# A graph attention kernel whose opening is written out anew: loads in pieces, first scores after two projections, two groups side by side

## The chip, the cores and the metric

One core of a Trainium2 chip runs the program. The metric is the device time of one execution in microseconds, as the median of several runs. The core's engines run side by side, each through its own list of instructions in order: TensorE (PE: matrix products and transposes into PSUM), VectorE (DVE), ScalarE (ACT: functions and copies), GpSimd (POOL) and SyncE (SP: issues all DMAs). An engine that must wait for another waits on a semaphore, and all that is behind the waiting instruction on that engine waits too.

## The reference

x is 64 graphs of 128 nodes with 384 features; adj is 64 weight matrices of 128 x 128, zero where there is no edge. Two graph blocks follow each other, each with a residual sum and a normalisation:

```
q, k, v = x @ Wq + bq, x @ Wk + bk, x @ Wv + bv          # 12 heads of 32
s = q k^T / sqrt(32) + beta * adj, and -9e15 where adj is 0
x = layernorm(x + softmax(s) v)
h = x
for l in 0, 1:                                           # second block, two layers
    u = (h (h Wl^T)^T) * triu(adj) + (h (h Wr^T)^T) * triu(adj, 1)^T
    e = exp(u / sqrt(384)) * adj
    h = relu(norm((e / sum e) @ (h Wlin^T + b_lin)) * a + b)
x = layernorm(x + h)
```

## The kernel before

The 64 graphs are 16 groups of four; a group has 512 columns (4 x 128 nodes). Each product of features with weights is taken as three matmuls (`split_product`): each operand is split into a high part in a short format and the remainder (hi and lo, "split"), and hi hi, hi lo and lo hi are summed over three pieces of 128 features, so that one product has nine matmuls.

Work is cut into units; each engine has a list of units and for each unit its own part of it. For a group g the units are:

- P (3): ScalarE copies x^T to xT_hi, GpSimd subtracts for xT_lo. x^T is loaded into cs, which the second block uses later.
- A (6): q and k of 128 features each; nine matmuls of 512 columns, then ScalarE adds the bias into qkT. B (4): V of one graph, nine matmuls of 384 columns, then VectorE adds the bias. The last A is also where VectorE makes the mask (`make_bias`).
- K (3): the scores of four heads into four PSUM banks. S (12, one a head): VectorE scales, masks and takes the row's maximum. Q: ScalarE's four exponentials of a head. T: TensorE transposes them, ScalarE copies them to prT. V (3): probabilities times V. O (3): ScalarE copies the result, TensorE transposes it back, VectorE divides by the sums, GpSimd adds x (xn).
- X: the normalisation (VectorE, and GpSimd for a power). D (3): the transposes of its result, split into hT_hi and hT_lo.
- For layers 0 and 1: N (6): left and right products with the node features, nine matmuls of 512 columns, split by ScalarE and VectorE in two PSUM banks in turn. H (4): the linear product, nine matmuls of 384 columns. U (2), M, E: the pair scores, their triangles (R makes them on GpSimd), exponential. C (4): the weighted sum. After layer 0, Y normalises and W (3) transposes, applies scale and relu and splits again (ScalarE, VectorE, GpSimd in a row); after layer 1, F ends the group. G (6): the split of one second-layer weight.

A steady turn i of the loop does the attention and layer 0 of group i, layer 1 of group i - 1 (beside the attention) and the projections P, A, B of group i + 1 (beside layer 0). Four lists give the order: `steady_tensor`, `steady_scalar`, `steady_vector`, and `steady` for GpSimd and SP. The two turns ahead of the loop take the list `first()` for all engines: turn -1 has P, A, B of group 0 with G 0 to 5 between them, and turn 0 the attention and layer 0 of group 0 with the projections of group 1 after the attention. The loop runs turns 1 to 14; `last()` gives turns 15 and 16.

Ahead of the lists, SP issues x^T as one transfer, then Wq, Wk and Wv whole, the small tables, the first two second-layer weights and x (L419 to L439); VectorE splits Wq, Wk and Wv one after another (L826 to L831). The second-layer weights go through two stages in turn, hl and cs (`w1_stage`), each load waiting for the split of the one before it in its stage, and the x^T of group 1 waits for all six (L372). In the first product TensorE waits for the whole of xT_lo and of the weight; the first scores wait for all ten projections of the group:

```
if c == 0:
    eng.wait_ge(qk_sb, (g + 1) * (2 * DC))
    eng.wait_ge(v_sb, (g + 1) * GB)
```

Of the kernel before, what the change touches and what calls it, by code (L numbers as in the profile page):

```python
# [38 lines left out]
def first():  # L39

    return [
# [23 lines left out]
    ]  # L65


def steady():

    return [  # L70
# [22 lines left out]
    ]  # L93


def last():

    return [
# [21 lines left out]
    ]  # L120


def steady_tensor():

    return [
# [52 lines left out]
def graph_blocks(nc, xT_d, xn_d, adj_d, adjT_d, wq_d, wk_d, wv_d, bq_d, bk_d, bv_d, beta_d,  # L178
                 wl_d, wr_d, wlin_d, blin_d, lna_col_d, lnb_col_d, lna_d, lnb_d, out_d):
    with ExitStack() as ctx:  # L180
# [146 lines left out]
        def some(value):  # L327

            return not isinstance(value, int) or value > 0
# [710 lines left out]
```

## Time and profile before

| What | Value |
|---|---|
| Median of 3 runs | 1544.83 us (1542.13 to 1549.58) |
| The profiled execution's own time | 1545.84 us |
| Its span | 1544.1 us, 30035 instructions |
| TensorE (PE) busy | 1445.7 us, 94% |
| VectorE (DVE), ScalarE (ACT), GpSimd (POOL) busy | 1098.0, 757.2, 286.8 us |
| HBM | 52.44 MB read, 25.17 MB written |
| Group L559, bias copies of q and k (ScalarE, 128 x 512) | 96 of them, mean 687 ns |
| Group L567, exponentials | 768 of them, mean 391 ns |
| Group L841, N and A matmuls of 512 columns | mean 402 to 422 ns each, pipelined |

Busy times of TensorE are those of pipelined instructions: one matmul is still busy when the next has begun, so that the distance of two starts is less than a duration, and stretches are better read from start to start. "PEclk" is the mean granted clock of a stretch, 1.00 at 2.4 GHz and 0.50 at 1.2 GHz. In the page's forty slices of the span TensorE is at nine tenths or more from the fourth to the thirty-seventh, with six and seven tenths in the first two.

### The profile page before, as it was taken

The page shows a single profiled execution, that of the slowest core. Times are in us where ns is not written, and L with a number is a line of the kernel's source. Part 1 is how long each engine was busy: PE and PEld are TensorE (multiplying, and loading weights), DVE is VectorE, ACT ScalarE, POOL GpSimd, SP SyncE. Part 2 cuts the span into 40 slices and gives each one's busy share as a digit, 9 for nine tenths or more (in the row PEclk, how much of TensorE's full clock was granted, in tenths as well). Part 3 has the DMA queues.
Part 4 walks back from the last instruction along what each step waited for, and adds up shares of the span by engine and source line. Part 5 has one row for each costly group of instructions (what it writes and reads, how often), then busy time and mean ns, then how long its engine had stood idle before and what let it go on. Part 6 is the DMA issues. An engine that isn't in the chain of part 4 may idle for free.

```text
span 1544.1 us, 30035 instructions
## 1 busy us (share of the span) xinstructions
PE 1445.7 (94%) x10144; PEld 1222.5 (79%) x10144; DVE 1098.0 (71%) x2380; ACT 757.2 (49%) x2401; POOL 286.8 (19%) x255
## 2 busy tenths in 40 slices
PE   6699999999999999999999999999999999999874
PEld 5487888888788888878888887888888888887663
DVE  4537777777677786777777676877867687776855
ACT  1725537283553727356372744628264462826421
POOL 4201212121121212112121211211121121111110
PEclk9699999999999999999999999999999999999987
DMA  7010020100202010020201002020100202010010
GB/s 218 22 48 22 28 90 27 68 20 27 88 27 88 27 68 20 27 88 27 88 27 68 20 27 88 27 88 27 54 35 27 88 27 88 20 53 22 29 62 21
DMA packets 27339, 77.95 MB, mean 50 GB/s; under 512 B 2736, under 2 KB 15024, under 8 KB 27312
## 3 DMA queue, kind: packets, MB, share of 16 engines
q1 hardware_dynamic: 27312, 77.61, 14.7%
q8 instruction: 15, 0.25, 0.1%
q14 instruction: 12, 0.10, 0.0%
HBM read 52.44 MB, written 25.17 MB: 50 GB/s over the span
## 4 chain that ended last, share of the span: by engine, by line
PE 78%; DVE 7%; issue 5%; POOL 5%; ACT 2%; DMA 1%; SPq 1%; POOLq 0%; ACTq 0%; DVEq 0%
PE bank_n L841 39%; PE bank_s L841 11%; PE bank_u L973 9%; PE bank_n L983 5%; PE bank_s L892 5%; PE bank_o L905 3%; POOL hT_lo L520 2%; PE bank_s L885 2%; DVE xn L700 2%; POOL xn L497 1%; DVE hT_hi L764 1%; PE bank_o L913 1%; ACT pr L567 1%; POOL rs L504 1%; PE bank_s L925 1%
## 5 line engine op out<-in xcount | busy, mean ns | idle before, releaser
L567 ACT ACTIVATE pr<-pr,nmax 128x128 f32<-128x128 f32 x768 | 297.1, 391 | 68.4 <-DVE nmax L671 68.4
L841 PE MATMUL bank_n<-hT_hi,w_hi 128*128 128x512 f32 x576 | 242.8, 422 | 18.5 <-POOL hT_lo L520 16.8
L711 DVE TENSOR_TENSOR nT_lo<-bank_n,nT_hi 128x512 fp32r<-128x512 f32 x192 | 132.6, 691 | 165.8 <-ACT nT_hi L597 164.9
L841 PE MATMUL bank_n<-hT_hi,w_lo 128*128 128x512 f32 x576 | 232.8, 404 | 0.0
L841 PE MATMUL bank_n<-hT_lo,w_hi 128*128 128x512 f32 x576 | 232.4, 403 | 0.0
L597 ACT ACTIVATE nT_hi<-bank_n 128x512 fp32r<-128x512 f32 x192 | 114.3, 595 | 203.7 <-PE bank_n L841 202.4
L666 DVE SCALAR_TENSOR_TENSOR pr<-bank_s,bias 128x512 f32<-128x512 f32 x192 | 131.3, 684 | 60.7 <-PE bank_s L885 28.2
L841 PEld LDWEIGHTS bank_n<-hT_hi,w_hi 128*128 128x128 f32 x576 | 111.6, 194 | 54.2 <-POOL hT_lo L520 20.1
L567 ACT ACTIVATION_READ_ACCUMULATOR pr<-pr,nmax 128x1 f32 x768 | 145.8, 190 | 0.0
L671 DVE TENSOR_REDUCE nmax<-pr 128x4 f32<-128x512 f32 x192 | 131.8, 686 | 6.6
L841 PE MATMUL bank_n<-w_hi,hT_hi 128*128 128x384 f32 x384 | 133.6, 348 | 0.0
L841 PEld LDWEIGHTS bank_n<-hT_hi,w_lo 128*128 128x128 f32 x576 | 111.2, 193 | 27.4
L841 PEld LDWEIGHTS bank_n<-hT_lo,w_hi 128*128 128x128 f32 x576 | 112.3, 195 | 23.4
L841 PE MATMUL bank_s<-xT_hi,w_hi 128*128 128x512 f32 x288 | 120.2, 417 | 11.1 <-POOL xT_lo L489 11.1
L841 PE MATMUL bank_n<-w_hi,hT_lo 128*128 128x384 f32 x384 | 130.0, 339 | 0.0
L841 PE MATMUL bank_n<-w_lo,hT_hi 128*128 128x384 f32 x384 | 129.9, 338 | 0.0
L601 ACT ACTIVATE uc<-uc 128x256 f32<-128x256 f32 x64 | 26.6, 416 | 200.0 <-DVE uc L731 200.0
L892 PE MATMUL bank_s<-ident,pr 128*128 128x128 f32 x768 | 112.1, 283 | 10.8 <-ACT pr L567 10.7
L497 POOL TENSOR_TENSOR xn<-xn,oT 128x512 f32<-128x512 f32 x48 | 62.0, 1293 | 315.7 <-DVE oT L680 315.7
L841 PE MATMUL bank_s<-xT_lo,w_hi 128*128 128x512 f32 x288 | 115.9, 403 | 0.0
L841 PE MATMUL bank_s<-xT_hi,w_lo 128*128 128x512 f32 x288 | 115.8, 402 | 0.0
L559 ACT ACTIVATE qkT<-bank_s,bqk 128x512 f32<-128x512 f32 x96 | 66.0, 687 | 100.3 <-PE bank_s L841 98.3
(103 smaller groups left out, 3115.3 us busy)
## 6 DMA issues: line engine op xcount, KB each, us to landing
cs<-xT_in SPq DMA_DIRECT2D x16, 768.0 KB, 4.3
xn<-xn_in SPq DMA_DIRECT2D x16, 768.0 KB, 4.3
out_dram<-xn SPq DMA_DIRECT2D x16, 768.0 KB, 5.4
pr<-out_dram SPq DMA_DIRECT2D x16, 768.0 KB, 4.3
out_dram<-cs SPq DMA_DIRECT2D x16, 768.0 KB, 4.4
adj<-adj_in SPq DMA_DIRECT2D x16, 256.0 KB, 4.1
adjT<-adjT_in SPq DMA_DIRECT2D x16, 256.0 KB, 3.0
hl<-wq_in SPq DMA_DIRECT2D x1, 576.0 KB, 5.6
```

Source lines behind the costliest of these rows:

```text
L497: eng.tensor_tensor(xn[:, :, cols], xn[:, :, cols], att.rearrange("p (b e) -> p b e", b=GB), ALU.add).then_inc(res0_ok, 1)
L559: eng.activation(qkT[:, c, side, :], s_banks[i % 2][:, :], ACT.Identity, bias=bqk[:, side, c:c + 1]).then_inc(qk_sb, 1)
L567: last = eng.activation(pr[:, q % 3, b, :], pr[:, q % 3, b, :], ACT.Exp, bias=nmax[:, q % 3, b:b + 1], accum_out=rsum[:, c, b, j:j + 1])
L597: eng.activation(nT_hi[:, m, side, :], n_banks[k % 2][:, :], ACT.Copy).then_inc(n_hi_ok, 1)
L666: eng.scalar_tensor_tensor(out=pr[:, q % 3, :, :], in0=s_banks[q % HPC][:, :].rearrange("p (b n) -> p b n", b=GB), scalar=float(1.0 / np.s ...
L671: eng.tensor_reduce(nmax[:, q % 3, :], pr[:, q % 3, :, :], AX.X, ALU.max, negate=True).then_inc(nmax_ok, 1)
L711: eng.tensor_tensor(nT_lo[:, m, side, :], n_banks[k % 2][:, :], nT_hi[:, m, side, :].bitcast(F32), ALU.subtract).then_inc(n_lo_ok, 1)
L841: last = eng.matmul(out, a(c), b(c), start=(c == 0 and n == 0), stop=(c == DC - 1 and n == 2))
L892: last = eng.transpose(s_banks[q % HPC][:, b * N:(b + 1) * N], pr[:, q % 3, b, :], ident[:, :])
L905: last = eng.matmul(bank_o[b * HD:(b + 1) * HD, j * N:(j + 1) * N], v[:, b, c * HPC + j, :], prT[:, j, b, :], start=True, stop=True)
L973: last = eng.matmul(bank_u[:, (b % 2) * 2 * N:(b % 2 + 1) * 2 * N], x[:, m, rows], y[:, m, :, rows], start=(m == 0 and n == 0), stop=(m == ...
L983: eng.matmul(n_banks[b % 2][:, 0:D + 1], uc[:, b, :], hl[:, b, :], start=True, stop=True).then_inc(c_mm, 1)
```

## The change

The lists `first`, `steady`, `last` become three times four: an opening, a middle and a closing list for TensorE, ScalarE, VectorE and for GpSimd with SP. The middle lists are the steady lists as they were; the opening has every unit of groups 0 and 1 up to group 1's W, and P, A, B of group 2, and stands in place of turns -1, 0 and 1. The loop runs turns 2 to 14.

- **Loads and first splits.** x^T of group 0 and Wq come in three pieces each, in turn, then Wk whole, the q and k biases, adj, beta, Wv, bv, two second-layer weights, adjT, and after Wv's split x and the rest. ScalarE makes the high parts of x^T, Wq and Wk piece by piece, VectorE the remainders, then the mask. Wv's split is a unit of its own, Z, on VectorE and GpSimd, staged in xn.
- **First products.** A0 and A1 wait piece by piece; K0 of group 0 waits for them alone. A of groups 0 and 1 uses the two n banks; V of groups 0 and 1 uses other banks (`v_bank`).
- **Side by side.** Group 0's A2 to A5 and B stand in its own attention, and group 1's P, A, B there too; group 1's attention stands beside group 0's layer 0; group 0's layer 1 follows by itself.
- **Second-layer weights.** All but the second go through hl; each load waits for the split before it; x^T of group 1 waits for two splits. N and H of group 0 wait for their own weight alone, and VectorE's H of group 0 waits for all six splits, since it writes hl.

The new opening list of TensorE up to the layers, and the core of the rest of the diff:

```diff
-def first():
+def opening_tensor():
+        (0, ("A", 0)), (0, ("A", 1)), (0, ("K", 0)), (0, ("A", 2)), (0, ("B", 0)), (0, ("T", 0)), (0, ("A", 3)),
+        (0, ("T", 1)), (0, ("T", 2)), (0, ("B", 1)), (0, ("T", 3)), (0, ("B", 2)), (0, ("K", 1)), (0, ("B", 3)),
+        (0, ("A", 4)), (0, ("T", 4)), (0, ("V", 0)), (0, ("A", 5)), (0, ("T", 5)), (0, ("O", 0)), (0, ("T", 6)),
+        (0, ("T", 7)), (0, ("V", 1)), (0, ("K", 2)), (0, ("O", 1)), (1, ("A", 0)), (1, ("A", 1)), (0, ("T", 8)),
+        (1, ("A", 2)), (0, ("T", 9)), (0, ("T", 10)), (0, ("T", 11)), (1, ("A", 3)), (0, ("V", 2)), (1, ("B", 0)),
+        (0, ("O", 2)), (1, ("B", 1)), (1, ("A", 4)), (1, ("B", 2)), (1, ("A", 5)), (0, ("D", 0)), (0, ("D", 1)),
+        (0, ("D", 2)), (1, ("B", 3)), (1, ("K", 0)), (0, ("N", 0, 0)), (0, ("N", 0, 1)), (1, ("T", 0)),
...
+        (0, ("U", 0, 1)), (0, ("H", 0, 2)), (0, ("H", 0, 3)), (1, ("T", 8)), (1, ("V", 1)), (0, ("C", 0, 0)),
+        (0, ("C", 0, 1)), (1, ("O", 1)), (0, ("C", 0, 2)), (1, ("T", 9)), (1, ("T", 10)), (0, ("C", 0, 3)),
+        (1, ("T", 11)), (1, ("V", 2)), (1, ("O", 2)), (0, ("W", 0)), (0, ("W", 1)), (0, ("W", 2)), (0, ("N", 1, 0)),
...
+def opening_scalar():
...
+        (0, ("Q", 6)), (0, ("O", 0)), (0, ("Q", 7)), (1, ("P", 0)), (1, ("P", 1)), (0, ("T", 4)), (0, ("T", 5)),
+        (0, ("T", 6)), (0, ("T", 7)), (0, ("A", 4)), (0, ("A", 5)), (1, ("P", 2)), (0, ("O", 1)), (0, ("Q", 8)),
...
+        (0, ("C", 0, 0)), (1, ("Q", 11)), (0, ("C", 0, 1)), (0, ("C", 0, 2)), (1, ("T", 8)), (0, ("C", 0, 3)),
+        (1, ("T", 9)), (1, ("T", 10)), (1, ("T", 11)), (1, ("O", 2)), (0, ("W", 0)), (0, ("W", 1)), (0, ("W", 2)),
...
+            for g, u in opening:
+                unit(u, g)
+            with eng.Fori(2, G - 1) as i:
...
                 if isinstance(g, int) and g == 1:
-                    eng.wait_ge(w1_lo_done, 3 * L)
+                    eng.wait_ge(w1_lo_done, 2)
...
+            for c in range(DC):
+                eng.dma_start(x_in[:, c * T:(c + 1) * T], xT_d[0][:, c, :]).then_inc(ld_x0[c], 16)
+                eng.dma_start(w0_stage[0][:, c, :], w0_src[0][:, c, :]).then_inc(ld_wq[c], 16)
+            eng.dma_start(w0_stage[1], w0_src[1]).then_inc(ld_wk, 16)
...
+            load_w1(0)
+            load_w1(1)
+            load_adjT(0)
+            eng.wait_ge(wv_lo_done, 1)
+            load_xn(0)
...
+                    eng.wait_ge(ld_xT, g * 16)
+                    eng.wait_ge(v_mm, g * GB)
+                    eng.wait_ge(qk_mm, g * (2 * DC))
...
+                    if isinstance(h, int) and h == 0:
+                        eng.wait_ge(w1_lo_done, 3 * L)
+                        eng.wait_ge(ld_w1, 6 * 16)
...
                 elif u[0] == "K":
                     c = u[1]
-                    if c == 0:
+                    if isinstance(g, int) and g == 0:
+                        eng.wait_ge(qk_sb, 2 * c + 2)
+                    elif c == 0:
                         eng.wait_ge(qk_sb, (g + 1) * (2 * DC))
                         eng.wait_ge(v_sb, (g + 1) * GB)
```

## Rows read from the trace of the kernel before

**Rows 1.** Stages: length, busy (count) of PE, PEld, DVE, ACT, POOL, PEclk, DMA, GB/s

```profile
11.10:39.50 28.40, 23.54 (x91) 19.62 (x91) 14.24 (x14) 4.14 (x6) 12.51 (x5) 0.94 0.63 189
39.50:80.80 41.30, 26.25 (x252) 18.87 (x253) 20.87 (x36) 27.92 (x114) 8.77 (x6) 0.60 0.06 20
80.80:92.50 11.70, 11.70 (x51) 9.44 (x49) 6.57 (x21) 3.53 (x6) 3.49 (x4) 0.82 0.25 91
92.50:131.30 38.80, 37.94 (x202) 33.19 (x201) 18.98 (x40) 10.48 (x18) 3.14 (x3) 1.00 0.11 34
131.30:172.30 41.00, 39.85 (x385) 33.78 (x386) 30.50 (x52) 32.56 (x124) 8.36 (x7) 1.00 0.08 30
131.30:222.00 90.70, 88.41 (x638) 75.01 (x638) 69.31 (x150) 47.09 (x150) 17.24 (x16) 1.00 0.15 52
```

**Rows 2.** TensorE's waits, 0 to 222 us: total, times, longest

```profile
PE bank_s L841 <- POOL xT_lo L489: 11.1, 1, 11.1
PE bank_s L892 <- ACT pr L567: 10.7, 12, 4.2
PE bank_s L841 <- DVE v L654: 4.0, 1, 4.0
```

**Rows 3.** Timeline of the opening: start, duration, engine, operation, idle before

```profile
0.82 0.41 SPq L377 DMA_DIRECT2D cs<-xT_in  x1
...
5.39 1.67 ACT L549 ACTIVATE xT_hi<-cs 128x512 fp32r<-128x512 f32 x3 [3.29 <-DMA cs<-xT_in]
...
8.30 1.58 DVE L830 TENSOR_TENSOR w_lo<-hl,w_hi 128x1152 fp32r<-128x1152 f32 x1
...
15.97 0.63 PE L841 MATMUL bank_s<-xT_hi,w_lo 128*128 128x512 f32 x1
...
16.40 0.52 PE L841 MATMUL bank_s<-xT_hi,w_hi 128*128 128x512 f32 x1
...
39.50 1.17 PE L885 MATMUL bank_s<-qkT 32*128 32x128 f32 x32 [0.84 <-ACT qkT L559]
```

**Rows 4.** DMA, 0 to 12 us: forty slices; one issue, size, us to landing

```profile
GB/s 0 0 0 0 0 0 225 82 410 287 369 512 369 297 384 353 312 384 346 321 335 375 343 333 384 379 379 364 399 401 399 382 367 275 133 131 123 77 128 77
...
qkT<-wk_in SPq DMA_DIRECT2D x1, 576.0 KB, 6.1
```

**Rows 5.** Chain of waits, 0 to 140 us: start, duration, what

```profile
11.42 8.05 DMA hl<-wl_in
19.57 1.36 DVE w_hi L645
21.00 2.54 POOL w_lo L483
23.56 4.00 DMA hl<-wlin_in
...
43.14 6.26 ACT pr L567 x32
...
90.54 2.10 PE bank_s L841 x9
92.64 14.29 PE bank_n L841 x63
106.92 1.59 PE bank_s L841 x9
...
111.69 2.15 PE bank_u L973 x18
...
117.58 1.29 PE bank_n L983 x4
```

**Rows 6.** TensorE's waits, 1425 to 1544 us

```profile
PE bank_u L994 <- DVE cs L749: 4.1, 1, 4.1
PE bank_n L841 <- POOL hT_lo L520: 3.9, 1, 3.9
```

More of the change, by code:

```diff
@@ L36, with opening_vector, opening_others, middle_tensor @@
 LN_EPS, L1_EPS, SUM_EPS = 1e-5, 1e-3, 1e-10
-def first():
+def opening_tensor():
     return [
[23 rows of a table removed]
[21 rows of a table added]
     ]
-def steady():
+def opening_scalar():
     return [
[22 rows of a table removed]
[20 rows of a table added]
     ]
-def last():
+def opening_vector():
     return [
[21 rows of a table removed]
-    ]
-def steady_tensor():
[24 rows of a table added]
+    ]
+def opening_others():
+    return [
[7 rows of a table added]
+    ]
+def middle_tensor():
     return [
@@ L174, in steady_vector, with middle_others, closing_tensor, closing_scalar @@
         (1, ("B", 2)), (1, ("B", 3)), (0, ("W", 2)),
+    ]
+def middle_others():
+    return [
[4 rows of a table added]
+    ]
+def closing_tensor():
+    return [
[13 rows of a table added]
+    ]
+def closing_scalar():
+    return [
[12 rows of a table added]
+    ]
+def closing_vector():
+    return [
[18 rows of a table added]
+    ]
+def closing_others():
+    return [
[4 rows of a table added]
     ]
@@ L251, in graph_blocks @@
         ld_w1 = sem("ld_w1")
-        ld_w0s = [sem(f"ld_w0s{i}") for i in range(3)]
+        ld_bqk = sem("ld_bqk")
+        ld_wq = [sem(f"ld_wq{c}") for c in range(DC)]
+        ld_wk = sem("ld_wk")
+        ld_wv = sem("ld_wv")
+        ld_x0 = [sem(f"ld_x0{c}") for c in range(DC)]
+        wv_hi_done = sem("wv_hi_done")
+        wv_lo_done = sem("wv_lo_done")
         ld_w1s = [sem(f"ld_w1s{i}") for i in range(3 * L)]
@@ L325, in graph_blocks, with v_bank @@
         out_ok = sem("out_ok")
+        def v_bank(g, b):
+            if isinstance(g, int) and g < 2:
+                return ((bank_u, bank_o), (bank_s0, bank_s1))[g][b % 2]
+            return s_banks[2 + b % 2]
         def some(value):
@@ L349, in graph_blocks, with over_turns @@
             "p (c n) -> p c n", c=DC)
-        w0_stage = [hl[:, 0:DC, 0:D], wk_stage, pr_flat[:, 0:DC * D].rearrange("p (c n) -> p c n", c=DC)]
-        w1_stage = [hl[:, 0:DC, 0:D], cs[:, 0:DC, 0:D]]
+        w0_stage = [hl[:, 0:DC, 0:D], wk_stage, xn[:, 0:DC, :]]
+        w1_stage = [hl[:, 0:DC, 0:D] if i != 1 else cs[:, 0:DC, 0:D] for i in range(3 * L)]
         w1_src = [w[l].rearrange("(c p) n -> p c n", p=P) for l in range(L) for w in (wl_d, wr_d, wlin_d)]
-        def over_turns(eng, unit, middle):
-            for i in (-1, 0):
-                for shift, u in first():
-                    if i + shift == 0 or (i + shift == 1 and u[0] != "G"):
-                        unit(u, i + shift)
-            with eng.Fori(1, G - 1) as i:
+        def over_turns(eng, unit, opening, middle, closing):
+            for g, u in opening:
+                unit(u, g)
+            with eng.Fori(2, G - 1) as i:
                 for shift, u in middle:
                     unit(u, i + shift)
-            for i in (G - 1, G):
-                for shift, u in last():
-                    if i + shift < G:
-                        unit(u, i + shift)
+            for shift, u in closing:
+                unit(u, G - 1 + shift)
         @block.sync
@@ L372, in load_xT @@
                 if isinstance(g, int) and g == 1:
-                    eng.wait_ge(w1_lo_done, 3 * L)
-                elif some(n := (g - 1) * DC):
-                    eng.wait_ge(yT_mm, n)
+                    eng.wait_ge(w1_lo_done, 2)
+                else:
+                    eng.wait_ge(yT_mm, (g - 1) * DC)
                     alone(eng)
@@ L406, in load_x1 @@
                 alone(eng)
-                if isinstance(h, int) and h == G - 1:
+                if isinstance(h, int) and h in (0, G - 1):
                     eng.wait_ge(h1_lo_ok, (h + 1) * DC)
@@ L433, in _ @@
             eng.dma_start(lnb_c[:, :], lnb_col_d).then_inc(ld_w1, 16)
[L434 to L439 removed]
             def unit(u, g):
                 if u[0] == "G":
[L443 to L449 removed]
+                    if u[1] >= 2:
+                        load_w1(u[1])
+                elif u == ("I", "xT"):
                     load_xT(g)
@@ L553, in unit @@
                     c, side = divmod(i, 2)
+                    early = isinstance(g, int) and g < 2
                     if isinstance(g, int) and g == 0:
-                        eng.wait_ge(ld_w0, 4 * 16)
+                        eng.wait_ge(ld_bqk, 2 * 16)
                     eng.wait_ge(qk_mm, g * (2 * DC) + i + 1)
-                    if some(n := g * DC):
+                    if isinstance(g, int) and g == 1:
+                        eng.wait_ge(s_mm, c + 1)
+                    elif some(n := g * DC):
                         eng.wait_ge(s_mm, n)
-                    eng.activation(qkT[:, c, side, :], s_banks[i % 2][:, :], ACT.Identity,
+                    eng.activation(qkT[:, c, side, :], (n_banks if early else s_banks)[i % 2][:, :], ACT.Identity,
                                    bias=bqk[:, side, c:c + 1]).then_inc(qk_sb, 1)
@@ L618, in unit @@
                     eng.wait_ge(yT_mm, h * DC + c + 1)
-                    eng.wait_ge(pt_mm, (h + 1) * NQ)
+                    eng.wait_ge(pt_mm, 2 * NQ if isinstance(h, int) and h == 0 else (h + 1) * NQ)
                     if some(n := h * GB):
@@ L623, in unit @@
                                    scale=lna_c[:, c:c + 1]).then_inc(h1_ok, 1)
-            over_turns(eng, unit, steady_scalar())
+            for c in range(DC):
+                eng.wait_ge(ld_x0[c], 16)
+                eng.activation(xT_hi[:, c, :], x_in[:, c * T:(c + 1) * T], ACT.Copy).then_inc(xT_hi_ok, 1)
+                eng.wait_ge(ld_wq[c], 16)
+                eng.activation(w0_hi[:, 0, c, :], w0_stage[0][:, c, :], ACT.Copy).then_inc(w0_hi_done, 1)
+            eng.wait_ge(ld_wk, 16)
+            for c in range(DC):
+                eng.activation(w0_hi[:, 1, c, :], w0_stage[1][:, c, :], ACT.Copy).then_inc(w0_hi_done, 1)
+            over_turns(eng, unit, opening_scalar(), middle_scalar(), closing_scalar())
         @block.vector
@@ L644, in unit @@
                     eng.wait_ge(ld_w1s[i], 16)
-                    eng.tensor_copy(w1_hi[:, i // 3, i % 3, :, :], w1_stage[i % 2]).then_inc(w1_hi_done, 1)
+                    eng.tensor_copy(w1_hi[:, i // 3, i % 3, :, :], w1_stage[i]).then_inc(w1_hi_done, 1)
+                elif u[0] == "Z":
+                    eng.wait_ge(ld_wv, 16)
+                    eng.tensor_copy(w0_hi[:, 2, :, :], w0_stage[2]).then_inc(wv_hi_done, 1)
                 elif u == ("A", 2 * DC - 1):
-                    make_bias(g)
+                    if some(g):
+                        make_bias(g)
                 elif u[0] == "B":
@@ L661, in unit @@
                         eng.wait_ge(pt_mm, n)
-                    if q < 3:
-                        if some(n := g * DC):
-                            eng.wait_ge(h1_lo_ok, n)
+                    if q < 3 and not (isinstance(g, int) and g < 2):
+                        eng.wait_ge(h1_lo_ok, g * DC)
                     eng.wait_ge(bias_ok, g + 1)
@@ L686, in unit @@
                 elif u == ("X", 0):
-                    if isinstance(g, int) and g == 0:
-                        eng.wait_ge(ld_w1, 6 * 16)
                     stats0(g, DC - 1)
@@ L847, in unit @@
                     m, side = divmod(u[1], 2)
+                    early = isinstance(g, int) and g < 2
                     if isinstance(g, int) and g == 0:
-                        eng.wait_ge(w0_lo_done, side + 1)
-                    if u[1] == 0:
-                        eng.wait_ge(xT_lo_ok, (g + 1) * DC)
-                    if u[1] < 2:
-                        if some(n := g * NQ):
-                            eng.wait_ge(pt_sb, n - HPC + 1 + u[1])
-                    else:
-                        eng.wait_ge(qk_sb, g * (2 * DC) + u[1] - 1)
+                        if u[1] >= 2:
+                            eng.wait_ge(qk_sb, u[1] - 1)
+                    else:
+                        if u[1] == 0:
+                            eng.wait_ge(xT_lo_ok, (g + 1) * DC)
+                        if early:
+                            eng.wait_ge(qk_sb, g * (2 * DC) + u[1] - 1)
+                        elif u[1] < 2:
+                            eng.wait_ge(pt_sb, g * NQ - HPC + 1 + u[1])
+                        else:
+                            eng.wait_ge(qk_sb, g * (2 * DC) + u[1] - 1)
@@ L857, in unit, with first_parts @@
+                    def first_parts(c):
+                        eng.wait_ge(xT_lo_ok, c + 1)
+                        eng.wait_ge(w0_lo_done, side * DC + c + 1)
                     cols = slice(m * P, (m + 1) * P)
-                    split_product(s_banks[u[1] % 2][:, :],
+                    split_product((n_banks if early else s_banks)[u[1] % 2][:, :],
                                   lambda c: w0_hi[:, side, c, cols], lambda c: w0_lo[:, side, c, cols],
-                                  lambda c: xT_hi[:, c, :], lambda c: xT_lo[:, c, :]).then_inc(qk_mm, 1)
+                                  lambda c: xT_hi[:, c, :], lambda c: xT_lo[:, c, :],
+                                  first_parts if isinstance(g, int) and g == 0 and u[1] < 2 else None).then_inc(qk_mm, 1)
@@ L861, in unit @@
                 elif u[0] == "B":
                     b = u[1]
-                    if b < 2:
-                        if some(n := g * DC):
-                            eng.wait_ge(x1T_lo_ok, n)
-                    else:
-                        eng.wait_ge(v_sb, g * GB + b - 1)
-                    if isinstance(g, int) and g == 0:
-                        eng.wait_ge(w0_lo_done, 3)
+                    if b >= 2:
+                        eng.wait_ge(v_sb, g * GB + b - 1)
+                    elif isinstance(g, int) and g == 0:
+                        eng.wait_ge(wv_lo_done, 1)
+                    elif isinstance(g, int) and g == 1:
+                        eng.wait_ge(pt_sb, NQ)
+                    else:
+                        eng.wait_ge(x1T_lo_ok, g * DC)
@@ L900, in unit @@
                         eng.wait_ge(att_ok, n)
-                        if c == 0:
+                        if c == 0 and not (isinstance(g, int) and g == 1):
                             eng.wait_ge(h1_ok, n)
@@ L952, in unit @@
                         eng.wait_ge(hl_sb, h * (GB * L) + GB * l + b - 1)
+                    if isinstance(h, int) and h == 0:
+                        eng.wait_ge(w1_lo_done, 3 * l + 3)
                     rows = slice(b * N, (b + 1) * N)
@@ L988, in unit @@
                     elif c == 1:
-                        eng.wait_ge(x1T_lo_ok, (h + 1) * DC)
+                        if isinstance(h, int) and h == 0:
+                            eng.wait_ge(att_ok, 2 * DC)
+                        else:
+                            eng.wait_ge(x1T_lo_ok, (h + 1) * DC)
                     else:
```

87 lines of the change are left out of this document (47 added, 40 removed), and 175 rows, old and new, of the table MASKED.

## The prediction, made before the changed kernel ran

> **What bounds the kernel now.** The stage table first [rows 1]. In the loop TensorE is the bound: in the turn from 131.3 to 222.0 it is busy for 88.41 of 90.7 us at a granted clock of 1.00, so that opening and end alone can give time back. The opening is another matter. From 39.5 to 80.8 runs the first group's attention by itself: TensorE is busy for 26.25 of 41.3 us, at a granted clock of 0.60 (much of it at 1.2 GHz), and what it does there would last 14 us at 2.4 GHz (below). Before that lie 39.5 us for ten projections. The waits of TensorE say why [rows 2]: 11.1 us until the first split of x^T is there, 10.7 us in twelve waits for exponentials, 4.0 us for one copy of V. The chain names what is behind the last [rows 5]: the load of a second-layer weight (8.05 us) and of the next one (4.00 us); VectorE's casts of them (1.36 us) stand in its queue ahead of the copies of V, of the bias and of the first scores. TensorE's work in the first 92.5 us is ten projections, the attention and four more products, 19.0 + 14.0 + 8.4 us at full speed (durations in step 2): half of the time goes elsewhere.
>
> **What is not changed.** The loop's lists keep their order on every engine, and the new closing lists are the old order sorted by engine. The loop makes 13 turns instead of 14, since group 1 is now written out in the opening. The wait on qk_mm that each P gains has long been met. I count 0 for all this; the load of group 1's x^T, which waited for all six splits, now waits for two.
>
> **Step 1: to the first scores.** Before, x^T is issued at 0.82 and landed when ScalarE starts at 5.39; Wq is split by 9.88, and GpSimd ends x^T's split at about 11.0, the first matmul's release [rows 2, 3]. After, x^T and Wq come in three pieces each. While the queue was full it moved 287 to 512 GB/s, mostly 340 to 400 [rows 4]; at 380 a piece of x (256 KB) takes 0.7 us and one of Wq (192 KB) 0.5, so the six land at about 4.0, 4.5, 5.2, 5.7, 6.4 and 6.9. ScalarE's copy of 512 columns is 1.67/3 = 0.56 us [rows 3]; of 384 columns the trace shows none: between 0.42 (by columns) and 0.56; I take 0.45. VectorE's subtraction is 1.58 us for 1152 columns at most, so 0.7 for 512 and 0.5 for 384. The chain: x piece 3 lands 6.4, copied 7.0, subtracted 7.65, Wq's last remainder 8.2. The first product's three thirds start at 5.8, 7.0 and 8.2; its matmuls step by 0.43 us as the old first ones did up to 16.40 [rows 3], so it ends at 9.5. Wk is issued seventh, near 3.6, behind the same bytes as before, when it landed 6.1 us after 3.13: at 9.2 [rows 4]; three copies and subtractions let the second product run from 10.2 to 14.0. Copy with bias, 0.7: **first scores at 15.2**, where they stood at 39.50 [rows 3]. Below that: 1.9 us less if the clock rises before the second product. Above: if the pieces moved at the 77 to 133 GB/s of the last slices of [rows 4], 1376 KB take 10 us or more in place of 3.6: 7 us later. I stay by the row of the same queue with 192 to 576 KB transfers in it.
>
> The Trainium skill, "DMA: Bandwidth & Descriptors", section "Bandwidth", speaks against small pieces: "Batch DMAs to ≥1 MiB for ≥75% of peak", with a fixed part of about 2.0 us for each. By its fit, an estimate, six pieces paid one after another take some 15 us, the first scores come 9 us later and the kernel ends at 1534. The row above does not bear it out: transfers of less than 1 MiB follow each other at 287 GB/s and more.
>
> **Step 2: first attention with the other projections in it.** From the first scores to the transposes D of group 0, TensorE now has ten 512-column products (group 0's A2 to A5, group 1's A0 to A5), seven of V, and the attention. A product is 2.10 us, a V product 1.59 [rows 5]: 21.0 + 11.1. The attention by itself: in the stretch 131.3 to 172.3 TensorE is busy for 39.85 us [rows 1], and beside the attention that holds one second layer: 6 x 2.10 + 4 x 1.59 + 2 x 2.15 + 2 x 1.29 = 25.8 [rows 5]. It leaves 14.0. Together 46.1 us. Can the others follow? ScalarE was busy for 27.92 us in the old first attention [rows 1], a head of exponentials being 6.26/4 = 1.57 [rows 5]; ten bias copies of 0.69 (the page's group L559) make it 35 of some 50. But it works in order, and I walked its list by these durations. TensorE stands still where scores wait for four copied heads (1.5 us before K1) and where V1 and K2 stand behind Q7, two P and four T of ScalarE (3.5 us). GpSimd's last P ends just before group 1's A0. That is 15.2 + 46.1 + 5 = 66; the walk, instruction by instruction, has **D at 65**, which I take. D, the last V product, a wait of 1.0 for its copy and group 1's K0 give the first left/right product N at 70.0; before it was at 92.5 [rows 5]. Gain so far 22.5 us. And at that point group 1's four V products, A4, A5 and K0 are done, which before were still to come: 6.4 + 4.2 + 1.1 = 11.7.
>
> The six second-layer weights now go, but for the second, through one stage, hl: load 4.00, cast 1.36, GpSimd's subtraction 2.54 [rows 5], 7.9 us a round at least. The new wait on SP for Wv's split (about 17 us) holds x of group 0, six small loads and the next weights; the first sum that needs x comes at 38. The last round's cast stands behind S7 of group 1, near 93, so its subtraction ends near 96, and VectorE's first H must wait for it, with M, H and S8 behind it: 1 to 2 us, counted below. Nothing in the old trace bounds this from above but a round's own 7.9.
>
> **Step 3: second attention beside the first layer.** Work: layer one with W is 37.94 less the B and A in that stretch, 6.4 and 4.2, so 27.4 [rows 1]; attention without K0 12.9; together 40.3. My walk gives 50.9 (70.0 to 120.9). The stalls: K1 for copied heads 1.1; C behind H's copy, the late splits and E about 1.9; V2 behind Q11, two C and four T on ScalarE 2.1; W, which comes 2 us late as only V2 and O2 lie between it and C3; and W to the second layer's first product, 3.8, with nothing between. The old end has the last two without cover at 4.1 and 3.9 [rows 6]. **10.6 us lost.** Between nothing and 16 (double the first three).
>
> **Step 4: the rest.** Second layer of group 0, then D and first layer of group 1, with group 2's projections: the same products as before. 2 us for VectorE's X0 and X1 between the N copies. The old stretch had (38.80 - 37.94) + (90.70 - 88.41) = 3.1 us of idle [rows 1], most of it the last K0 and N waits; those I take as gone.
>
> **Clock.** My walk has 2.4 GHz from the first scores on. The old clock fell in the first attention and after the 4.0 us wait, and on restart the first 5.3 us (11.1 to 16.40) ran at 0.43 in place of 2.10/9 = 0.23 a matmul: 2.4 us lost each time. I count one such restart at W to N and one more in step 2: 5 us.
>
> **Sum.** -22.5 - 11.7 - 3.1 + 10.6 + 2 + 5 = -19.7. The profiled execution took 1545.84 (span 1544.1 and 1.7 around it): 1526.1. It lies 1.0 above the median of the runs, 1544.83, so **1525**.
>
> **Rivals.**
> 1. My walk makes the stalls too long, waits overlapping more than it has them, and the clock holds: 4 (step 2), 7 (step 3) and 3 (clock) less, **1511**. For: in 131.3 to 172.3 products and attention share TensorE with 1.15 us idle. Against: W to N has no work in it. Chance 0.13.
> 2. ScalarE's order eats half: bias copies and x copies stand between the exponentials in both attentions, and each delays the next head. Ten of 0.69 and three of 0.56 are 8.6 us in the first, the new stalls behind C and E some 3.4 in the second: **1537**. For: the old chain runs through ScalarE's exponentials all along the attention. Chance 0.15.
> 3. The small pieces load slowly: +7, **1532**. Chance 0.06.
> 4. Slower: the clock stays at 1.2 GHz from the first scores to D. Then 46.1 us of work are 46.1 x 0.43/0.235 = 84: +38, less 4 of stalls and 3 already counted, so -19.7 + 31 = +11: **1556**. It decides from 24 us of work (44 us of time) at half clock. For: granted 0.60 in the old first attention. Against: there nothing lay beside it; with products beside it 131.3 to 172.3 shows 1.00, and the old projections raised the clock in 5.3 us. Chance 0.06.
>
> **Chances.** Forecast, stalls and clock between half and double: 1517 to 1533, 0.60. About 0.5% (7.7 us) is what a measurement of this kernel can tell from no change, so faster means below 1537: 0.60 + 0.13 + 0.06 + half of rival 2, 0.87. Same: the other half, 0.08. Slower: 0.05. Range 1510 to 1539, which leaves out rival 4, the upper part of rival 2 and gains above 35 us.
>
> **What would show it.** First K0 at 15 (step 1: 13 to 17; 22 would be rival 3); D of group 0 near 65 and granted clock near 1.00 from 20 to 65 (0.5 to 0.6 is rival 4); first N at 70; a TensorE wait of about 4 us for hT_lo near 117 to 121; group 2's first scores near 202 with the clock's 5 us, where they stood at 222; turns of 90.6 from there on. If that point comes at 222 or later, or the turns change, the prediction is wrong, and its reasons with it.

## The result, and the profile after

The changed kernel takes **1521.26 us** (median of 4 runs, 1519.60 to 1525.24); the kernel before took 1544.75 beside it (4 runs). The ratio is 0.9848, 95% interval 0.9817 to 0.9879: 23.5 us less, where 19.7 were forecast. The profiled execution is the slowest of the four, 1525.24 us with a span of 1523.5; against the profiled execution of before, from which the forecast was made, the gain is 20.6 us. One of the ten executions of the kernel in experiment 4 took 2388.80 us at a granted clock of 0.56 and is left out of its median.

Where it was won is seen at one point that both kernels pass with the same work ahead of them: group 2's first scores. They stood at 221.96 us and stand at 199.71. All that follows took 1322.1 us before and takes 1323.8 now. The opening won 22.2 us, and the rest gave 1.7 back.

The stages of the changed kernel, by the points that the prediction named: first matmul to first scores; to the transposes D of group 0; to its first N; to its second layer; to group 2's first scores; and three turns (columns as in [rows 1]):

```profile
5.54:16.98 11.44, 9.03 (x18) 5.27 (x19) 5.76 (x10) 4.92 (x9) 1.43 (x1) 1.00 0.86 301
16.98:68.24 51.26, 48.41 (x406) 40.88 (x406) 31.45 (x62) 33.39 (x123) 20.95 (x14) 0.97 0.27 87
68.24:73.19 4.95, 4.17 (x55) 3.76 (x53) 4.83 (x8) 2.15 (x4) 2.53 (x1) 1.00 0.07 10
73.19:122.37 49.18, 41.13 (x370) 34.30 (x366) 35.96 (x74) 34.47 (x126) 9.98 (x8) 0.97 0.18 60
122.37:199.71 77.34, 75.47 (x382) 64.79 (x382) 49.06 (x110) 21.40 (x39) 13.46 (x13) 0.98 0.17 59
199.71:289.58 89.87, 88.45 (x634) 75.05 (x635) 67.01 (x148) 47.03 (x150) 16.00 (x15) 1.00 0.15 49
289.58:379.85 90.27, 88.27 (x634) 75.03 (x634) 67.38 (x149) 47.01 (x150) 16.88 (x16) 1.00 0.14 48
379.85:471.50 91.65, 89.66 (x635) 76.19 (x635) 67.46 (x149) 47.15 (x150) 16.88 (x16) 0.98 0.14 50
```

In the first row the clock column misleads: it reads 1.00, but all eighteen matmuls there run at the pace of 1.2 GHz (0.43 us from start to start where none waits, see the opening below).

The second row is the old lonely attention of 41.3 us, busy for 26.25 at a clock of 0.60 [rows 1]: it now holds ten products and seven of V as well, and TensorE is busy for 48.41 of 51.26 us at 0.97. TensorE's waits from 0 to 200 us (columns as in [rows 2]):

```profile
PE bank_n L978 <- DVE w_lo L960: 7.1, 3, 5.5
PE bank_n L978 <- POOL hT_lo L631: 4.3, 1, 4.3
PE bank_o L1058 <- ACT prT L689: 3.5, 2, 1.9
PE bank_s L1038 <- DVE v L783: 1.4, 2, 0.8
PE bank_n L978 <- DVE nT_lo L837: 1.2, 1, 1.2
PE bank_s L1045 <- ACT pr L681: 0.8, 2, 0.6
...
```

The 11.1 us for xT_lo, the 10.7 for exponentials and the 4.0 for a copy of V [rows 2] have become 7.1 (for w_lo), 0.8 and 1.4; 3.5 us for copied probabilities and 4.3 for hT_lo stand where there were 0.7 and 0.8. The end is as before [rows 6]: 4.1 and 4.0 us.

The opening in order of time, TensorE first (columns as in [rows 3]):

```profile
5.54 0.76 PE L978 MATMUL bank_n<-xT_hi,w_hi 128*128 128x512 f32 x1 [5.54 <-DVE w_lo L960]
...
7.81 0.77 PE L978 MATMUL bank_n<-xT_hi,w_hi 128*128 128x512 f32 x1 [0.65 <-DVE w_lo L960]
...
10.34 0.76 PE L978 MATMUL bank_n<-xT_hi,w_hi 128*128 128x512 f32 x1 [0.91 <-DVE w_lo L960]
...
11.96 0.76 PE L978 MATMUL bank_n<-xT_hi,w_hi 128*128 128x512 f32 x1
...
15.09 0.63 PE L978 MATMUL bank_n<-xT_lo,w_hi 128*128 128x512 f32 x1
15.51 0.63 PE L978 MATMUL bank_n<-xT_hi,w_lo 128*128 128x512 f32 x1
16.98 1.17 PE L1038 MATMUL bank_s<-qkT 32*128 32x128 f32 x32 [0.84 <-ACT qkT L673]
```

And ScalarE's copies of the same pieces, with their waits:

```profile
3.57 0.63 ACT L743 ACTIVATE xT_hi<-cs 128x512 fp32r<-128x512 f32 x1 [1.48 <-DMA cs<-xT_in]
...
7.38 0.63 ACT L743 ACTIVATE xT_hi<-cs 128x512 fp32r<-128x512 f32 x1 [0.50 <-DMA cs<-xT_in]
9.08 0.52 ACT L745 ACTIVATE w_hi<-hl 128x384 fp32r<-128x384 f32 x1 [1.07 <-DMA hl<-wq_in]
10.70 1.35 ACT L748 ACTIVATE w_hi<-qkT 128x384 fp32r<-128x384 f32 x3 [1.10 <-DMA qkT<-wk_in]
```

The three thirds of the first product start at 5.54, 7.81 and 10.34, where 5.8, 7.0 and 8.2 were forecast. ScalarE shows why: each of the four rows waits for a DMA, the last piece of Wq until 9.08 (forecast 6.9) and Wk until 10.70 (9.2). The DMA's forty slices of the first 12 us, to be read against [rows 4]:

```profile
GB/s 0 0 0 0 0 0 109 96 312 367 379 350 230 316 150 258 304 359 319 278 249 289 309 309 297 333 305 233 200 254 311 238 171 91 237 360 386 410 394 399
```

Full slices before were mostly at 340 to 400; here most of those from 3.6 us on are at 230 to 330, with dips to 150 and 91.

### The profile page after: what moved, and what is told of

Its sections match the earlier page's. It is cut to its first block, busy times and chain, and to the rows that moved or that the text cites. A ratio compares the mean times of both kernels' runs of the same rounds, so it can differ in the third digit from the quotient of the medians.

```text
span 1523.5 us, 29912 instructions
## 1 busy us (share of the span) xinstructions
PE 1438.3 (94%) x10144; PEld 1215.9 (80%) x10144; DVE 1092.1 (72%) x2384; ACT 759.9 (50%) x2407; POOL 284.4 (19%) x253
## 3 DMA queue, kind: packets, MB, share of 16 engines
q1 hardware_dynamic: 27632, 77.61, 14.7%
## 4 chain that ended last, share of the span: by engine, by line
PE 78%; DVE 8%; issue 6%; POOL 5%; ACT 2%; DMA 1%; SPq 0%; POOLq 0%; ACTq 0%; DVEq 0%
PE bank_n L978 40%; PE bank_s L978 10%; PE bank_u L1130 9%; PE bank_n L1140 5%; PE bank_s L1045 5%; PE bank_o L1058 3%; PE bank_s L1038 2%; POOL hT_lo L631 2%; DVE xn L826 2%; DVE hT_hi L893 1%; POOL xn L608 1%; PE bank_o L1066 1%; POOL rs L615 1%; PE bank_s L1078 1%; ACT pr L738 1%
## 5 line engine op out<-in xcount | busy, mean ns | idle before, releaser
L1130 PE MATMUL bank_u<-nT_hi,hT_hi 128*128 128x256 f32 x384 | 111.3, 290 | 0.0
L1130 PE MATMUL bank_u<-nT_hi,hT_lo 128*128 128x256 f32 x384 | 108.4, 282 | 0.0
L1130 PE MATMUL bank_u<-nT_lo,hT_hi 128*128 128x256 f32 x384 | 108.4, 282 | 0.0
L1045 PE MATMUL bank_s<-ident,pr 128*128 128x128 f32 x768 | 106.1, 274 | 1.0 <-ACT pr L681 1.0
L978 PE MATMUL bank_s<-xT_hi,w_hi 128*128 128x512 f32 x252 | 104.2, 414 | 0.0
```

Source lines behind the costliest of these rows:

```text
L978: last = eng.matmul(out, a(c), b(c), start=(c == 0 and n == 0), stop=(c == DC - 1 and n == 2))
L1045: last = eng.transpose(s_banks[q % HPC][:, b * N:(b + 1) * N], pr[:, q % 3, b, :], ident[:, :])
L1130: last = eng.matmul(bank_u[:, (b % 2) * 2 * N:(b % 2 + 1) * 2 * N], x[:, m, rows], y[:, m, :, rows], start=(m == 0 and n == 0), stop=(m == ...
```

## The experiments

**Position, not time, as the measure.** Each experiment is read at group 2's first scores (K0 of group 2) and at group 0's, since the loop behind them is the same in all but the last three, and single times scatter by some 5 us. The kernel before took 1544.75 us beside the changed kernel, 1545.85 beside experiments 1 to 4 and 1546.93 beside 5 to 7:

| Kernel | First scores, group 0 | Second layer, group 0 | First scores, group 2 | Median, us |
|---|---|---|---|---|
| before | 39.50 | – | 221.96 | 1544.75 |
| changed | 16.98 | 122.37 | 199.71 | 1521.26 |
| whole transfers | 14.64 | 120.03 | 197.36 | 1522.86 (one run) |
| all ten projections first | 29.07 | 133.57 | 212.03 | 1537.37 |
| group 1's projections after the attention | 16.17 | 131.04 | 208.10 | 1531.88 |
| both | 28.53 | 143.20 | 221.38 | 1545.40 |
| copies of V early | 16.11 | 120.41 | 198.00 | 1519.80 |
| the same, remainder on VectorE | 15.55 | 119.92 | 197.12 | 1501.15 |
| the same, and whole transfers | 15.40 | 118.78 | 195.85 | 1500.70 |

**1. Whole transfers.** x^T and Wq as one transfer each; the splits stay in pieces.

```diff
-            for c in range(DC):
-                eng.dma_start(x_in[:, c * T:(c + 1) * T], xT_d[0][:, c, :]).then_inc(ld_x0[c], 16)
-                eng.dma_start(w0_stage[0][:, c, :], w0_src[0][:, c, :]).then_inc(ld_wq[c], 16)
+            eng.dma_start(x_in[:, 0:DC * T], xT_d[0]).then_inc(ld_x0[0], 16)
+            eng.dma_start(w0_stage[0], w0_src[0]).then_inc(ld_wq[0], 16)
```

> The changed kernel, but x^T of group 0 and Wq come as one transfer each (768 and 576 KB, as in the kernel before); ScalarE splits x^T first and Wq behind it, VectorE takes the remainders as they come. Theory (the pieces moved 1344 KB more slowly than whole transfers did, which takes away what an earlier start gives): x^T at 5.4 and Wq at 6.9 as in the kernel before, Wk near 9.2 instead of 10.7, first scores at 16.8, within 0.5 of the changed kernel's 16.98; group 2's first scores within 0.5 of 199.7. Rival (the pieces give what the prediction's step 1 says, and their lateness has another cause, such as the small tables behind them): the last third of the first product moves from 10.3 to 12, first scores at 19 or later.

Both expectations fell: the first scores came earlier, not at the same place or later. TensorE in that kernel, and ScalarE's copy of Wk:

```profile
8.09 0.76 PE L980 MATMUL bank_n<-xT_hi,w_hi 128*128 128x512 f32 x1 [8.09 <-DVE w_lo L962]
...
10.36 0.63 PE L980 MATMUL bank_n<-xT_hi,w_lo 128*128 128x512 f32 x1
10.78 0.45 PE L980 MATMUL bank_n<-xT_hi,w_hi 128*128 128x512 f32 x1
11.07 0.40 PE L980 MATMUL bank_n<-xT_lo,w_hi 128*128 128x512 f32 x1
11.30 0.40 PE L980 MATMUL bank_n<-xT_hi,w_lo 128*128 128x512 f32 x1
...
14.64 1.17 PE L1040 MATMUL bank_s<-qkT 32*128 32x128 f32 x32 [0.84 <-ACT qkT L672]
```

```profile
8.46 1.35 ACT L748 ACTIVATE w_hi<-qkT 128x384 fp32r<-128x384 f32 x3 [0.29 <-DMA qkT<-wk_in]
```

and its DMA slices from 0 to 12 us:

```profile
GB/s 0 0 0 0 0 0 184 184 266 348 410 430 348 394 318 338 358 389 389 312 312 338 379 379 301 260 286 212 134 175 311 348 364 394 389 389 323 236 287 343
```

The first matmul is 2.55 us later than in pieces, but then the first two products run without a gap, and Wk is there early (copied from 8.46 on, not 10.70). The head start of the pieces was lost behind the last ones. The clock adds to it: here the step from matmul to matmul falls from 0.43 to 0.23 us behind the sixth, while in the changed kernel all eighteen step by 0.43. Twelve matmuls at 0.195 us less are 2.3 us, the whole difference at the first scores; at one pace they would stand at 17.0 in both (an estimate from these steps), about where the theory had them. What the expectation left out is the clock, not the landing. How much is it worth? Four kernels with the same pieces have their first scores at 16.98, 16.17, 16.11 and 15.55, with 18, 15, 18 and 15 matmuls at 0.43; two with whole transfers at 14.64 and 15.40, with 6 and 10: about 1 us on the mean, no more than the slow matmuls explain, and in time nothing that runs can tell (experiment 7). Why the clock rises earlier in some of them no run here shows. Pieces are not the source of the gain.

**2 to 4. Where the 22 us come from.** One undoes the early first scores (all ten projections of group 0 ahead of K0), one the filling of the first attention with group 1's projections, the third undoes both. TensorE's list, and ScalarE's and VectorE's alike:

```diff
 # all ten projections first
-        (0, ("A", 0)), (0, ("A", 1)), (0, ("K", 0)), (0, ("A", 2)), (0, ("B", 0)), (0, ("T", 0)), (0, ("A", 3)),
+        (0, ("A", 0)), (0, ("A", 1)), (0, ("A", 2)), (0, ("A", 3)), (0, ("A", 4)), (0, ("A", 5)), (0, ("B", 0)),
+        (0, ("B", 1)), (0, ("B", 2)), (0, ("B", 3)), (0, ("K", 0)), (0, ("T", 0)), (0, ("T", 1)), (0, ("T", 2)),
 # group 1's projections after the attention
-        (0, ("T", 7)), (0, ("V", 1)), (0, ("K", 2)), (0, ("O", 1)), (1, ("A", 0)), (1, ("A", 1)), (0, ("T", 8)),
+        (0, ("T", 7)), (0, ("V", 1)), (0, ("K", 2)), (0, ("O", 1)), (0, ("T", 8)), (0, ("T", 9)), (0, ("T", 10)),
+        (0, ("T", 11)), (0, ("V", 2)), (0, ("O", 2)), (1, ("A", 0)), (1, ("A", 1)), (1, ("A", 2)), (1, ("A", 3)),
```

> The changed kernel, but TensorE, ScalarE and VectorE take all ten projections of group 0 before the first scores, as the kernel before does; everything else stays, group 1's projections still stand beside the first attention. Theory (these eight products, 4 x 2.10 + 4 x 1.59 = 14.8 us, fill time in which TensorE waits for VectorE and ScalarE anyway): first scores at 31 to 32, the first two chunks of the attention as long as before, so group 2's first scores move by 13 (11 to 15), to 213; the kernel takes 1534, ratio to the kernel before 0.993. Rival (the products and their copies lengthen the attention they stand in, so that taking them out shortens it by half of what they cost): by 7 or less, 207, the kernel at 1528.

> The changed kernel, but group 1's projections come after the first attention instead of in its last part; the first scores stay after two projections. Theory: from K2 to V2 TensorE then stands still for what A0 to A3 (8.4 us) covered, less 1 to 2 us by which four bias copies less on ScalarE bring V2 forward; behind V2 the same products are needed as cover for the normalisation, and all of them run there: group 2's first scores move by 7 (5 to 9), to 207, kernel at 1528, ratio 0.989. Rival (the last part is bound by the order of ScalarE's copies, the projections there are free to move): by 3 or less, kernel at 1524 or less.

> Both moves together: all of group 0's projections before the first scores, group 1's after the first attention, which then stands alone as in the kernel before. The earlier loads and splits, the staging of the second-layer weights and the second attention beside the first layer stay. Theory: the two costs add, 13 + 7 = 20 (17 to 23), group 2's first scores at 219 to 220 against 221.96 in the kernel before; kernel at 1541, ratio 0.998: loads, staging and the second attention's place give 2 us together. Rival (they give 8 or more by themselves, since the first scores come at 32 instead of 39.5): group 2's first scores at 213 or less, kernel at 1535.

Measured at group 2's first scores: +12.3, +8.4 and +21.7 us. The ratios to the kernel before are 0.9946 (0.9926 to 0.9966), 0.9908 (0.9881 to 0.9936) and 0.9992 (0.9976 to 1.0009). All three meet the theory within 1.7 us in place (and within 5 in time), and the rivals' bounds fall. Only the first scores of experiments 2 and 4 come earlier than expected, at 29.07 and 28.53 in place of 31 to 32. The two parts add up (20.7 of 21.7), and without them the rest of the change (loads, splits, staging, the second attention beside the first layer) leaves the kernel where it was. What comes back is the old wait; TensorE's waits, 0 to 200 us, with all projections first, and then with both undone:

```profile
PE bank_s L1038 <- ACT pr L674: 10.4, 7, 3.2
...
```

```profile
PE bank_s L1038 <- ACT pr L674: 13.9, 10, 3.2
...
```

The kernel with both undone, in the stretch from its first scores to 66 us (columns as in [rows 1]):

```profile
28.53:66.00 37.47, 20.32 (x217) 14.60 (x216) 24.20 (x38) 26.88 (x112) 14.89 (x11) 0.69 0.20 60
```

TensorE is busy for 20.32 of 37.47 us at a granted clock of 0.69, the picture of [rows 1]. Yet the first scores of this kernel come 11 us earlier than before. Where did these 11 us go? From group 0's first scores to group 2's, and the part of it from group 1's on, in the kernel before, in this one, and the second part in the changed kernel (columns as in [rows 1]):

```profile
39.50:221.96 182.46, 164.25 (x1134) 136.46 (x1134) 115.69 (x246) 89.02 (x288) 32.60 (x28) 0.90 0.13 43
131.29:221.96 90.67, 88.37 (x634) 74.98 (x634) 69.28 (x150) 47.09 (x150) 17.21 (x16) 1.00 0.15 51
```

```profile
28.53:221.38 192.85, 163.62 (x1135) 136.43 (x1134) 120.24 (x250) 89.63 (x288) 45.60 (x34) 0.90 0.17 54
92.90:221.38 128.48, 118.54 (x780) 100.76 (x780) 86.02 (x186) 55.87 (x165) 23.45 (x20) 0.97 0.16 55
```

```profile
72.08:199.71 127.63, 117.70 (x780) 100.08 (x780) 86.01 (x186) 55.87 (x165) 23.45 (x20) 0.97 0.17 59
```

With the same work and the same mean clock (0.90), TensorE stands idle for 29.2 us in place of 18.2. Of these, 9.9 lie behind group 1's first scores (2.3 before), where the second attention now stands beside the first layer and the second layer comes by itself; the changed kernel has them too (step 3 in the next section). So the earlier start and the new places of group 1's attention and group 0's second layer about cancel, which is argued from these rows, as no run has one without the other. The gain of 22 us comes in as TensorE has other products beside the exponentials.

**5. Copies of V early.** The loop's two waits stayed in the changed kernel, so they were tried next: VectorE's copies B2 and B3 of the next group go ahead of its three W units.

```diff
-        (1, ("Y", 3)), (1, ("Y", 4)), (1, ("Y", 5)), (1, ("W", 0)), (1, ("W", 1)), (2, ("B", 2)), (1, ("W", 2)),
-        (2, ("B", 3)),
+        (1, ("Y", 5)), (2, ("B", 2)), (2, ("B", 3)), (1, ("W", 0)), (1, ("W", 1)), (1, ("W", 2)),
```

> The changed kernel, but VectorE's last two copies of V of the next group stand ahead of its three W units, in the loop and for group 2 in the opening (before: one between W1 and W2, one behind W2). In the changed kernel TensorE still waits in the loop 14.7 us in 14 waits for such a copy (before the next group's first scores) and 11.2 us in 13 waits for GpSimd's remainder hT_lo (before the second layer). Theory: of the two the remainder is the bound, since the copies delay VectorE's high part of W by 1.0 us a pair, so the first scores come some 0.3 to 0.7 us earlier and the second layer's first product no earlier than by 0.4: 4 to 8 us less over 13 turns, 1514 to 1518. Rival: the copies alone are the bound: both waits go nearly whole, over 20 us less, 1500 or below.

1519.80 us (ratio 0.9828, 0.9800 to 0.9857), 1.5 below the changed kernel, which the intervals don't tell apart: neither theory nor rival. The waits of its loop, 200 to 1400 us:

```profile
PE bank_n L973 <- POOL hT_lo L626: 13.7, 14, 3.2
PE bank_s L1033 <- ACT qkT L668: 11.1, 13, 0.9
```

In the changed kernel they were 11.2 for hT_lo and 14.7 for the copy of V. Behind that copy stood ScalarE's copy of q and k, only 0.2 us a turn sooner; the expectation had overlooked it. It had also overlooked that in the opening TensorE makes the last V product of group 2 behind the W transposes and the last A. VectorE now stands at that copy with W behind it, and the second layer's first product of group 1 waits:

```profile
197.38 0.56 DVE L778 TENSOR_TENSOR v<-bank_s,bv_b 128x384 f32<-128x384 f32 x1 [4.43 <-PE bank_s L973]
```

```profile
202.40 0.50 PE L973 MATMUL bank_n<-hT_hi,w_hi 128*128 128x512 f32 x1 [3.23 <-POOL hT_lo L626]
```

The first turn now lasts 94.01 us in place of 89.87. That takes back 4.1 of the 7.5 us that the other twelve give: 0.3 us each, and two long turns in place of five (last section).

**6. Remainder on VectorE.** The same, and hT_lo is taken by VectorE right behind hT_hi (0.69 us) in place of GpSimd (1.27 us).

```diff
 # VectorE, unit W
                     eng.tensor_copy(hT_hi[:, c, :], x_pr[:, c, :]).then_inc(h1_hi_ok, 1)
+                    eng.wait_ge(h1_hi_ok, h * DC + c + 1)
+                    eng.tensor_tensor(hT_lo[:, c, :], x_pr[:, c, :], hT_hi[:, c, :].bitcast(F32),
+                                      ALU.subtract).then_inc(h1_lo_ok, 1)
```

> As the run with the copies early, and the remainder hT_lo is taken by VectorE right behind its high part, instead of by GpSimd (whose instruction for 512 columns takes over a microsecond). Theory: the wait of 4.31 us between W and the second layer in the opening falls by about 2 us, that in the closing turns by as much, and the loop's 13 waits for hT_lo (11.2 us) and 14 for the copies of V (14.7 us) shrink by about 1.2 us a turn in sum: 17 + 4 us less than the changed kernel, 1500 to 1506. Rival: VectorE, 67.4 of 90.6 us busy in a turn, is late with the scores then (3 x 0.69 more behind W): at most 0.3 us a turn, 1515 to 1519.

**1501.15 us** (ratio to the kernel before 0.9708, 0.9684 to 0.9732), as the theory had it: 20.1 us less than the changed kernel (21.6 by the two ratios), and the rival falls. Its loop waits, 200 to 1400 us:

```profile
PE bank_s L1030 <- ACT qkT L662: 11.1, 13, 0.9
PE bank_n L970 <- DVE nT_lo L826: 2.1, 12, 0.2
PE bank_n L970 <- DVE hT_lo L884: 2.0, 1, 2.0
...
```

One of its turns (columns as in [rows 1]):

```profile
289.54:378.81 89.27, 88.16 (x634) 75.02 (x635) 67.91 (x152) 46.96 (x150) 13.05 (x12) 1.00 0.14 49
```

The wait for hT_lo is gone from the loop but for its first turn, and a turn is 89.27 us in place of 90.27. That is 1.0 us a turn, not the 1.2 of the theory. In the opening the wait between W and the second layer fell from 4.31 to 2.52 us, at the end from 4.0 to 2.5. The two profiled executions differ by 24.0 us (the changed kernel's is its slowest): 12.3 are twelve turns of the loop, 6.7 the clock (last section), as five turns of the changed kernel's thirteen last 1.3 us more than the others and none of the twelve behind the first here, 2.6 the opening and 4.9 the end; the first turn gives 2.6 back (92.43 us, as in experiment 5). The theory had neither the clock nor the first turn, so that its number is met in part by luck.

**7. Both.** Whole transfers and VectorE's remainder in one kernel, by the edits of 1, 5 and 6.

> Both changes in one kernel: x^T of group 0 and Wq as one transfer each (that run had its first scores at 14.64 us where the changed kernel had 16.98, and group 2's first scores at 197.36 against 199.71), and VectorE's remainder with the copies early. Theory: the two gains lie on the same path one behind the other and add: first scores at 14.6, and 2.3 us less than the run with VectorE's remainder alone. Rival: the earlier landing in the run with whole transfers was chance (the three runs with pieces had 16.2 to 17.0 for the same list): first scores at 16 or later and no difference.

1500.70 us (0.9706, 0.9681 to 0.9730), first scores at 15.40: the opening is 1.3 us shorter than in experiment 6 at group 2's first scores, the time 0.45, within the scatter. Of the 1.3 us only 0.15 stand at the first scores; 1.0 is a stretch at a lowered clock in the first attention of experiment 6 that this kernel doesn't have (from group 0's first scores to group 1's 55.00 against 54.02 us). The theory's 2.3 us aren't there, and the rival's bound of 16 isn't met either. Pieces or whole makes about a microsecond, and that by the clock.

## Why the prediction was right

The numbers below are the profiled executions', forecast against measured. The mechanism held: the first attention, filled with other products, is where the time came back. That group 2's first scores come out within 2.6 us owes something to luck, as the steps' errors cancel in part: +1.8, +1.5, -1.7, and -4.1 for step 4 with the clock.

- **Step 1, mis-sized by 1.8 us.** First scores at 15.2 against 16.98. The term that failed is the landing of the six pieces at 380 GB/s "at about 4.0, 4.5, 5.2, 5.7, 6.4 and 6.9": ScalarE could begin the last piece of x at 7.38, the last of Wq only at 9.08 and Wk at 10.70 (forecast 9.2), so that the second product began at 11.96 in place of 10.2. The rate of whole transfers [rows 4] was taken for pieces. Rival 3, which has 22, is out. The Trainium skill, "DMA: Bandwidth & Descriptors", section "Bandwidth", is right in sign here (smaller transfers move at a lower rate): with the whole transfers of experiment 1 Wk could be copied 2.2 us sooner. The size is another matter: paying the fixed part six times over would have cost 9 us by the prediction's estimate, and the first scores of experiment 1 lie 2.3 us apart. The fixed part and its fit stand on that page for transfers that GpSimd issues (section "Anatomy of one DMA — SWDGE (gpsimd) path"); these are issued by SyncE.
- **Step 2, right, with two errors that cancel.** First scores to D: 49.8 forecast, 51.26 measured. The stalls are half of the forecast 5 us: 0.57 and 1.92 us before T3 and V1. The work was 46.1 in the forecast and is 48.41 by the busy time, of which some 1.1 us is a stretch at a lower clock (below). D to the first N: 5.0 forecast, 4.95 measured, with a wait of 0.78 for the copy of V. VectorE's H waited for the last split, as forecast "1 to 2 us", though TensorE shows no wait behind it:

```profile
98.00 0.56 DVE L847 TENSOR_TENSOR hl<-bank_n,blin_b 128x384 f32<-128x384 f32 x1 [1.80 <-POOL w_lo L589]
```

- **Step 3, stalls too long by 2.6.** 50.9 forecast, 49.18 measured. Idle time is 8.05 us (49.18 - 41.13) in place of 10.6: K1 0.74 (1.1), C nothing that shows (1.9), V2 1.61 (2.1), O2 and W 1.28 (2), W to the second layer 4.31 (3.8). The uncovered 4.3 us is the step's best-founded term, read from [rows 6], and it came where it was expected:

```profile
122.37 0.80 PE L978 MATMUL bank_n<-hT_hi,w_hi 128*128 128x512 f32 x1 [4.31 <-POOL hT_lo L631]
```

- **Step 4 and the clock, too dear.** Second layer to group 2's first scores: 81.4 with the clock's 5 us counted in, 77.34 measured. The clock cost about 2.8 in all: 1.1 in the first attention (K2 of group 0 to K0 of group 1 takes 28.43 us here, 27.35 in two kernels of experiments 5 and 7 with the same list and no such stretch) and some 1.7 behind W (54 matmuls in 14.51 us, at 0.234 a matmul 12.8 with the last one's end). Of the 2 us for the copies around X0 and X1, 1.2 came (nT_lo above). Steps 1 to 4 and the clock together: group 2's first scores forecast at 202, measured at 199.71.
- **"What is not changed", 1.7 off.** The thirteen turns take 1179.9 in place of 1178.8 us and the end 143.8 in place of 143.4. A turn without a clock stretch lasts 90.27 in place of 90.16 us; why, no run here shows. The forecast turn of 90.6 lies between these and the longer ones.
- **Rivals.** Rival 4 (1.2 GHz from the first scores to D) needed a clock near 0.5; the row has 0.97. Rival 2 needed 8.6 us of stalls in the first attention; there are 2.5. Rival 1 wanted 4 us less in step 2, 7 in step 3 and 3 by the clock; the stalls are 2.5 and 2.6 us shorter and the clock 2.2 cheaper, and step 1 and step 2's longer work ate most of that. That the other products would find room beside the exponentials was argued from rows of other stretches; experiments 2 to 4 have now shown it.

## What to carry to other kernels

An engine that idles at a low clock in a lonely stage is worth filling with independent products of a neighbour group; here two such fillings were worth 12 and 8 us and added up, while loading in pieces gave nothing. A new order can also cost what an earlier start gives: 11 us at the first scores were gone at group 2's. Before a wait of a microsecond in a loop is left alone, look at what comes last in it: moving one copy only showed the next one (1.5 us), and taking a slow engine out of the chain gave 19 more, a part of it through the clock.

## What was not expected of the hardware

The granted clock falls in some turns of the loop and not in others, with the same instructions and the same waits ahead. In the changed kernel each turn but the first starts with a wait of about 1.07 us, 1.17 us of scores and a wait of 0.87. After that, in the turn from 379.85, the matmuls step by 0.43 us in place of 0.23, with the granted clock at 0.50 (1.2 GHz) from 382 to 385. TensorE in order of time, and then that stretch (columns as in [rows 1]):

```profile
379.85 1.17 PE L1038 MATMUL bank_s<-qkT 32*128 32x128 f32 x32 [1.07 <-DVE v L783]
381.89 0.79 PE L978 MATMUL bank_n<-hT_hi,w_hi 128*128 128x512 f32 x1 [0.87 <-POOL hT_lo L631]
382.48 0.63 PE L978 MATMUL bank_n<-hT_lo,w_hi 128*128 128x512 f32 x1
382.90 0.63 PE L978 MATMUL bank_n<-hT_hi,w_lo 128*128 128x512 f32 x1
```

```profile
382.00:385.00 3.00, 3.00 (x7) 2.36 (x8) 2.90 (x5) 1.52 (x8) 0.00 (x0) 0.50 0.00 0
```

The turn before has the same two waits (1.08 and 0.87) and stays at 2.4 GHz: 90.27 us against 91.65. Of thirteen turns five are long, in the kernel before (91.4 to 91.5 against 90.2) as in the changed one; with the copies early it is two of twelve behind the first turn, and with only the first of the two waits left (0.86 us, and 0.2 for nT_lo, experiments 6 and 7) none. So a pair of short waits cost more than its length, 1.3 us in five of thirteen turns; this may also be part of the scatter between runs, which no run here tells apart. It isn't chance from turn to turn: the long turns are the third, fourth, eighth, ninth and thirteenth in the changed kernel and in experiment 1 alike, and in experiments 2 to 4 there are four, again neighbours and five turns on (fourth, fifth, ninth and tenth in experiment 2, one turn later in 3 and two in 4). What decides whether a given pair lowers the clock, no run here shows.
